# Last cross attention: three PSUM pairs shared by both score passes, one maximum per chunk, and values scaled and rounded two chunks at a time

### What is the reference?

```python
H, hd = NUM_HEADS, HEAD_DIM                      # 16, 16
q = (x @ Wq + bq).reshape(1, B * N, H, hd)
kv = (cond @ Wkv + bkv).reshape(1, -1, 2, H, hd)  # all 12,000 tokens
q = _fq_sym(q * scale, axis=-1)                   # rounded to 127 steps
k = _fq_sym(k, axis=-1)
v = _fq_sym(v, axis=2)                            # one step size per channel over all tokens
attn = softmax(einsum('bhqd,bhkd->bhqk', q, k), axis=-1)
attn = _fq_unsigned(attn, axis=-1)                # rounded to 255 steps of the row's largest
out = einsum('bhqk,bhkd->bqhd', attn, v)
return out.reshape(B, N, C) @ Wp + bp
```

### What was edited?

1. First and second pass share three PSUM pairs (banks 0-1, 2-3, 4-5) in turn. A first pass of chunk g+14 now goes into the pair that the exponential of chunk g has emptied, and so waits for it; a second pass of chunk g+2 goes into the pair of the first pass before, and waits for its maximum.
2. In the steady part the maximum is one VectorE instruction over 1,000 columns and not two over 500.
3. TensorE's order per chunk becomes: both halves of the first pass, both halves of the second pass, transpose, weighing. The transpose of chunk g so stands behind four score matmuls that come after the exponential of g.
4. VectorE takes the maximum before the copy of the chunk, and not after it.
5. ScalarE copies every second chunk's transposed steps (4 of 8, was 5 of 8), VectorE the others.
6. GpSimd scales the values of two chunks in one instruction, and they are rounded two chunks at a time, a quarter of them on VectorE as before.

```diff
-    V_AHEAD, BY_VECTOR = 3, 4
-    VECTOR_COPIES = 1, 4, 6
+    V_AHEAD, BY_SCALAR, BY_VECTOR = 3, 2, 4
...
-        self.score_ps = [P.ps[0:S2, 2 + 2 * r:4 + 2 * r, 0:KC] for r in range(2)]
...
-        self.v_steps = [s.sb(f"v_steps{r}", [KP, self.TILES, 2 * HD]) for r in range(2)]
+        self.v_steps = [s.sb(f"v_steps{r}", [KP, 2 * self.TILES, 2 * HD]) for r in range(2)]
...
-    def first_bank(self, g, k):
-
-        return self.P.ps[0:S2, 2 * (self.turn_of(g) % 2 if g < self.AHEAD else 0) + k, 0:KC]
+    def pair(self, at):
+
+        return self.P.ps[0:S2, 2 * (at % 3):2 * (at % 3) + 2, 0:KC]
+
+    def first_pair(self, g):
+
+        return self.pair(self.turn_of(g) % 2 if g < self.AHEAD else 2 * (g - self.AHEAD) + 2)
+
+    def second_pair(self, g):
+
+        return self.pair(max(0, 2 * g - 1) if g - 2 < self.PAIRS * self.NC - self.AHEAD else 1 + g % 2)
+
+    def maxima_done(self, turns):
+
+        return turns + min(turns, self.AHEAD)
...
-        wait(pe, self.max_done, 2 * self.turn_of(g) + k - (3 if g <= self.AHEAD else 1))
-        self.scores(self.first_bank(g, k), g, k).then_inc(self.first_done, 1)
+        if g < self.AHEAD:
+            wait(pe, self.max_done, 2 * self.turn_of(g) + k - 3)
+        else:
+            pe.wait_ge(self.exp_done, g - self.AHEAD + 1)
+        self.scores(self.first_pair(g)[:, k, :], g, k).then_inc(self.first_done, 1)
...
+            if g >= 3 and g - 3 + self.AHEAD < self.PAIRS * self.NC:
+                pe.wait_ge(self.max_done, self.maxima_done(self.AHEAD + g - 2))
             for k in range(2):
-                last = self.scores(self.score_ps[g % 2][:, k, :], g, k)
+                last = self.scores(self.second_pair(g)[:, k, :], g, k)
...
         for g in range(chunks):
-            turn(g)
             if g + self.AHEAD < chunks:
-                first(g + self.AHEAD, 0)
-            if g + 2 < chunks:
+                for k in range(2):
+                    first(g + self.AHEAD, k)
                 second(g + 2)
+                turn(g)
             else:
-                P.keep_busy(2, 1)
+                turn(g)
+                if g + 2 < chunks:
+                    second(g + 2)
+                else:
+                    P.keep_busy(2, 1)
             if g >= 2 and g % 2 == 0:
                 weigh(g - 2)
                 weigh(g - 1)
-            if g + self.AHEAD < chunks:
-                first(g + self.AHEAD, 1)
...
-        return g % 8 not in self.VECTOR_COPIES and g + self.AHEAD < self.PAIRS * self.NC
+        return g % self.BY_SCALAR == 0 and g + self.AHEAD < self.PAIRS * self.NC
...
+        pool.wait_ge(self.keys.part2_done, 2 * self.keys.SLABS)
+        for w in range(self.PAIRS * self.NC // 2):
+            tiles, p = self.values_of(w)
+            if w >= 2:
+                self.wait_rounded(pool, 2 * (w - 2))
+            nc.gpsimd.tensor_tensor(self.v_steps[w % 2][:], self.keys.v32[:, tiles, p * 2 * HD:(p + 1) * 2 * HD],
+                                    self.keys.row[:, p * 2 * HD:(p + 1) * 2 * HD].unsqueeze(1).broadcast_to([KP, 2 * self.TILES, 2 * HD]), ALU.mult)\
                 .then_inc(self.v_scaled, 1)
+            if w % self.BY_VECTOR != 0:
+                pool.wait_ge(self.v_scaled, w + 1)
+                nc.gpsimd.tensor_scalar(self.v8[:, tiles, p, :], self.v_steps[w % 2][:], ROUND, -ROUND, ALU.add, ALU.add)\
                     .then_inc(self.v8_by_pool, 1)
...
-        for k in range(2):
-            dve.wait_ge(self.first_done, 2 * self.turn_of(g) + k + 1)
-            nc.vector.tensor_reduce(self.largest[:, p % 2, 2 * c + k:2 * c + k + 1], self.first_bank(g, k), X_AXIS, ALU.max).then_inc(self.max_done, 1)
+        if g < self.AHEAD:
+            for k in range(2):
+                dve.wait_ge(self.first_done, 2 * self.turn_of(g) + k + 1)
+                nc.vector.tensor_reduce(self.largest[:, p % 2, 2 * c + k:2 * c + k + 1], self.first_pair(g)[:, k, :], X_AXIS, ALU.max).then_inc(self.max_done, 1)
+        else:
+            dve.wait_ge(self.first_done, 2 * self.turn_of(g) + 2)
+            nc.vector.tensor_reduce(self.largest[:, p % 2, 2 * c:2 * c + 2], self.first_pair(g), X_AXIS, ALU.max).then_inc(self.max_done, 1)
...
         for g in range(chunks):
+            if g + self.AHEAD < chunks:
+                self.maxima(dve, g + self.AHEAD)
             if not self.by_scalar(g):
                 copied(g)
...
             if g + self.V_AHEAD < chunks:
                 rounded_values(g + self.V_AHEAD)
-            if g + self.AHEAD < chunks:
-                self.maxima(dve, g + self.AHEAD)
```

More of the change, by code:

```diff
@@ L1718, in second @@
             if g == 0:
-                pe.wait_ge(self.max_done, 2 * self.AHEAD)
+                pe.wait_ge(self.max_done, self.maxima_done(self.AHEAD))
+            if g >= 3 and g - 3 + self.AHEAD < self.PAIRS * self.NC:
+                pe.wait_ge(self.max_done, self.maxima_done(self.AHEAD + g - 2))
             for k in range(2):
-                last = self.scores(self.score_ps[g % 2][:, k, :], g, k)
+                last = self.scores(self.second_pair(g)[:, k, :], g, k)
             last.then_inc(self.score_done, 1)
@@ L1771, in tensor @@
                 weigh(g - 1)
-            if g + self.AHEAD < chunks:
-                first(g + self.AHEAD, 1)
             if g == chunks - self.NC // 2:
-                pe.wait_ge(self.max_done, 2 * chunks)
+                pe.wait_ge(self.max_done, self.maxima_done(chunks))
                 add_groups(0)
@@ L1809, in exponential @@
             wait(act, self.turn_done, g - 1)
-            nc.scalar.activation(self.steps[g % 2][:, 0:self.CHUNK].rearrange("p (k n) -> p k n", k=2), self.score_ps[g % 2], ACT.Exp, bias=self.bias[:, p % 2:p % 2 + 1],
+            nc.scalar.activation(self.steps[g % 2][:, 0:self.CHUNK].rearrange("p (k n) -> p k n", k=2), self.second_pair(g), ACT.Exp, bias=self.bias[:, p % 2:p % 2 + 1],
                                  scale=self.queries.pair_scale[:, p:p + 1], accum_out=self.sums[:, p, c:c + 1]).then_inc(self.exp_done, 1)
@@ L1822, in by_scalar, with values_of @@
     def by_scalar(self, g):
-        return g % 8 not in self.VECTOR_COPIES and g + self.AHEAD < self.PAIRS * self.NC
+        return g % self.BY_SCALAR == 0 and g + self.AHEAD < self.PAIRS * self.NC
+    def values_of(self, w):
+        p, c = divmod(2 * w, self.NC)
+        return slice(c * self.TILES, (c + 2) * self.TILES), p
     def wait_rounded(self, engine, g):
-        by_vector = g // self.BY_VECTOR + 1
+        by_vector = g // 2 // self.BY_VECTOR + 1
         engine.wait_ge(self.v8_done, by_vector)
-        wait(engine, self.v8_by_pool, g + 1 - by_vector)
+        wait(engine, self.v8_by_pool, g // 2 + 1 - by_vector)
     def gpsimd(self, pool):
@@ L1834, in gpsimd @@
         pool.wait_ge(self.keys.row_ready, 1)
[L1835 to L1840, removed]
+        pool.wait_ge(self.keys.part2_done, 2 * self.keys.SLABS)
[5 more added lines that the diff above has]
+                                    self.keys.row[:, p * 2 * HD:(p + 1) * 2 * HD].unsqueeze(1).broadcast_to([KP, 2 * self.TILES, 2 * HD]), ALU.mult)\
                 .then_inc(self.v_scaled, 1)
-            if g % self.BY_VECTOR != 0:
-                pool.wait_ge(self.v_scaled, g + 1)
-                nc.gpsimd.tensor_scalar(self.v8[:, c * self.TILES:(c + 1) * self.TILES, p, :], self.v_steps[g % 2][:], ROUND, -ROUND, ALU.add, ALU.add)\
+            if w % self.BY_VECTOR != 0:
+                pool.wait_ge(self.v_scaled, w + 1)
+                nc.gpsimd.tensor_scalar(self.v8[:, tiles, p, :], self.v_steps[w % 2][:], ROUND, -ROUND, ALU.add, ALU.add)\
                     .then_inc(self.v8_by_pool, 1)
@@ L1849, in maxima @@
         p, c = divmod(g, self.NC)
-        for k in range(2):
-            dve.wait_ge(self.first_done, 2 * self.turn_of(g) + k + 1)
-            nc.vector.tensor_reduce(self.largest[:, p % 2, 2 * c + k:2 * c + k + 1], self.first_bank(g, k), X_AXIS, ALU.max).then_inc(self.max_done, 1)
+        if g < self.AHEAD:
[5 more added lines that the diff above has]
+            nc.vector.tensor_reduce(self.largest[:, p % 2, 2 * c:2 * c + 2], self.first_pair(g), X_AXIS, ALU.max).then_inc(self.max_done, 1)
         if c == self.NC - 1:
-            dve.wait_ge(self.max_done, 2 * self.turn_of(g) + 2)
+            dve.wait_ge(self.max_done, self.maxima_done(self.turn_of(g) + 1))
             link(nc.vector.tensor_reduce(self.m[:], self.largest[:, p % 2, :], X_AXIS, ALU.max, negate=True))
@@ L1872, in rounded_values @@
         def rounded_values(g):
-            p, c = divmod(g, self.NC)
-            if g % self.BY_VECTOR != 0:
+            w = g // 2
+            if g % 2 or w % self.BY_VECTOR != 0:
                 return
-            dve.wait_ge(self.v_scaled, g + 1)
-            nc.vector.tensor_scalar(self.v8[:, c * self.TILES:(c + 1) * self.TILES, p, :], self.v_steps[g % 2][:], ROUND, -ROUND, ALU.add, ALU.add)\
+            tiles, p = self.values_of(w)
```

(2 more changed lines are left out.)

### Where does the old version spend its time?

How to read it: one execution, slowest core, us unless ns; L and a number is a source line. 1 busy time by engine, 2 the same in 40 slices (tenths; PEclk the granted TensorE clock), 3 DMA queues, 4 the chain that set the end, 5 groups by cost and what they waited for, 6 DMA issues and landing times.

```text
span 647.3 us, 11703 instructions; the slowest of 8 cores (637.8 to 647.3 us)
## 1 busy us (share of the span) xinstructions
PE 588.9 (91%) x4343; PEld 317.0 (49%) x4343; DVE 426.9 (66%) x736; ACT 394.9 (61%) x696; POOL 261.6 (40%) x252
## 2 busy tenths in 40 slices
PE   5987999999999898999999999948899999998897
PEld 2564545464565344444444444423455555555443
DVE  1367555141214349889888888869899999998542
ACT  3235342752543265777777777631899999998731
POOL 2000010000150003445445445535798998899500
PEclk9999897999999699999999999969999999999999
DMA  7963450009921211445455355296344443448103
GB/s 208 281 169 71 115 147 0 2 27 260 216 56 47 83 48 48 143 162 175 140 170 179 126 181 176 87 209 180 97 120 121 120 119 102 121 117 316 53 0 102
DMA packets 51049, 82.51 MB, mean 127 GB/s; under 512 B 5950, under 2 KB 37823, under 8 KB 50994
## 3 DMA queue, kind: packets, MB, share of 16 engines
q1 hardware_dynamic: 50994, 81.77, 44.0%
HBM read 63.27 MB, written 18.49 MB: 126 GB/s over the span
## 4 chain that ended last, share of the span: by engine, by line
PE 43%; DVE 23%; issue 21%; DMA 5%; ACT 4%; POOL 4%; SPq 0%; POOLq 0%; ACTq 0%; DVEq 0%
PE banks L1372 10%; PE banks L1698 10%; PE banks L1730 5%; DVE k_whole L1538 5%; DVE k_scale L1533 4%; DVE x_largest L1852 3%; DVE x_r8T L1866 2%; PE banks L1741 2%; PE banks L623 2%; DVE k_rest L1548 2%; PE banks L628 2%; PE banks L1382 2%; DMA w_down<-in_f_w_down 2%; DVE k_inv L1535 2%; PE banks L637 2%
## 5 line engine op out<-in xcount | busy, mean ns | idle before, releaser
L1372 PE MATMUL banks<-k_wkv,k_ctx 128*125 128x512 f32 x384 | 170.4, 593 | 1.3 <-ACT banks L1435 1.3
L1810 ACT ACTIVATE x_steps<-banks,x_bias,q_pair_scale 112x1000 uint16<-112x1000 f32 x96 | 113.6, 1183 | 27.0 <-DVE x_bias L1859 18.0
L1852 DVE TENSOR_REDUCE x_largest<-banks 112x1 f32<-112x500 f32 x192 | 122.3, 675 | 9.7 <-PE banks L1698 8.6
L1698 PE MATMUL banks<-x_kS,q_qS 96*112 96x500 bf16 x384 | 111.4, 386 | 10.1 <-DMA x_kS<-k_parts 6.6
L1372 PEld LDWEIGHTS banks<-k_wkv,k_ctx 128*125 128x125 f32 x384 | 69.6, 188 | 78.7 <-issue 77.5
L1514 POOL TENSOR_TENSOR k_k<-k_scale,k_whole 125x1536 f32<-125x1536 f32 x16 | 44.9, 2807 | 104.4 <-DVE k_whole L1543 95.4
L1844 POOL TENSOR_SCALAR values<-x_v_steps 125x256 f16<-125x256 f32 x72 | 77.7, 1079 | 6.3
L1839 POOL TENSOR_TENSOR x_v_steps<-values,k_row 125x256 f32<-125x256 f32 x96 | 68.4, 723 | 15.3 <-DVE values L1877 15.3
L1508 POOL TENSOR_TENSOR k_part<-k_rest,k_part 128x750 bf16<-128x750 f32 x32 | 50.1, 1567 | 55.8 <-ACT k_part L1454 55.8
L1698 PEld LDWEIGHTS banks<-x_kS,q_qS 96*112 96x112 bf16 x384 | 42.3, 130 | 37.7 <-DVE x_largest L1852 12.5
L1730 PE MATMUL banks<-ident,x_steps 112*128 112x112 bf16 x768 | 53.3, 212 | 7.8 <-DVE x_r8T L1866 4.6
(11 more groups left out here) (288 smaller groups left out, 871.0 us busy)
## 6 DMA issues: line engine op xcount, KB each, us to landing
x_kS<-k_parts SPq DMA_DIRECT2D x48, 375.0 KB, 3.7
k_parts<-k_part SPq DMA_DIRECT2D x47, 375.0 KB, 3.6
k_ctx<-in_all_ctxT SPq DMA_DIRECT2D x16, 750.0 KB, 5.6
w_in<-in_f_w_in SPq DMA_DIRECT2D x20, 384.0 KB
w_down<-in_f_w_down SPq DMA_DIRECT2D x20, 192.0 KB
w_in<-in_f_w_in SPq DMA_DIRECT2D x10, 352.0 KB
w_in<-in_f_w_in SPq DMA_DIRECT2D x6, 512.0 KB
w_down<-in_f_w_down SPq DMA_DIRECT2D x10, 176.0 KB
```

The costliest lines, as they stand in the source:

```text
L1372: last = nc.tensor.matmul(self.kv_ps[t // 2 % self.PAIR_RING][:, t % 2, :], self.ctx[s % self.CTX_RING][:, c, j * KP:(j + 1) * KP], self.w ...
L1698: return self.P.nc.tensor.matmul(bank, self.queries.qS[:, g // self.NC, :], slot[:, at:at + KC], start=True, stop=True)
L1810: nc.scalar.activation(self.steps[g % 2][:, 0:self.CHUNK].rearrange("p (k n) -> p k n", k=2), self.score_ps[g % 2], ACT.Exp, bias=self.bia ...
L1852: nc.vector.tensor_reduce(self.largest[:, p % 2, 2 * c + k:2 * c + k + 1], self.first_bank(g, k), X_AXIS, ALU.max).then_inc(self.max_done, 1)
```

### What were the times without the change?

| | us |
|---|---|
| median of 3 runs | 660.57 (650.99 to 694.44) |
| profiled execution, own time | 649.04 |
| its slowest core's span (core 1) | 647.3 |
| spans of the 8 cores | 637.8 to 647.3 |
| this attention's exponentials, first to last start | 455.1 to 609.0 |

### What happened to the run time?

The kernel now needs 1.0% more time.

The changed kernel is slower: 1.0104 times the kernel before, with a 95% interval of 1.0062 to 1.0147 (medians 656.4 us after and 655.8 us before; a few executions in which cores ran at a lower clock pull both medians up, and the ratio leaves them out).

What follows compares the result with a forecast made beforehand. No one engine alone, or the loop between them, was taken to set the pace; engine savings against a loop of 1.60 to 1.65 us per chunk summed to -2 to +2 us, giving 659 us, range 645 to 674.

Steps and rivals of the forecast that it cites:

- The work of the engines: In the stage, per chunk: VectorE saves 0.07 to 0.15 us but copies 0.08 more, ScalarE saves 0.07, GpSimd gets lighter.
- it ends as idle time: In the steady chunks TensorE idles for the exponential and the savings end as slack, -2 to +2 us over some 82 chunks.
- the length of that loop: Exponential, four score matmuls, transpose, ScalarE's copy, next exponential: 3.2 to 3.3 us for two chunks, 1.60 to 1.65 per chunk.
- four hand-overs: Waits between the links of the new loop, 0.03 to 0.05 us each, added to 3.09 us of work.
- The 0.82 us for four score matmuls: TensorE's first and second pass in the new loop, taken as 1.01 us less 0.19 waited.
- the pace of before: Exponentials of the old stage start 1.62 us apart over 96 chunks; the new loop was claimed to be about as fast.
- the bound of before: In the old stage TensorE, VectorE and ScalarE are each busy over 90%, so no one engine alone sets the pace.
- The other side: Second pass waits for the maximum before it, 0.15 us more per chunk, 674 us; slower by over 2% had chance 0.20.

### Why the prediction of no change was wrong, and the kernel is 1% slower

**The main cause.** In the kernel before, TensorE's own instructions for two chunks of 1,000 keys, eight score matmuls, two transposes and two weighings, go round in 3.08 us. The change made TensorE wait in every such round, which now takes 3.34 us. Two chains of nearly the same length stand side by side. In the first, with three PSUM pairs for both passes the first pass of a chunk waits for an exponential, and the second pass, the transpose, ScalarE's copy and the exponential two chunks on follow it one by one, 3.31 us by itself. The second is first pass, 1.19 us maximum, VectorE's copy behind it, transpose, weighing and the next first pass, 3.34 us. That both bind was shown by shortening them: with ScalarE's copy cut from 0.54 to 0.36 us two chunks still took 3.34 us, with the maximum cut from 1.19 to 0.68 us 3.31, and with both cut 3.12, where the chain of waits is TensorE alone. With VectorE's copy cut from 0.61 to 0.38 us they took 3.31. The stage from the first to the last exponential went from 153.9 to 159.5 us by the change, and was 149.0 us with both chains cut.

**What stays open.** How the loss divides between the parts of the change is shown for two of them only. With ScalarE's old share of the copies put back (5 of 8 in place of 4) the stage took 157.1 us on the four cores whose clock stayed up, 2.4 of the 5.6 us less; with both engine orders put back it took 4 us more. No run kept the old PSUM banks under the new order, or put back the two maxima of 500 columns.

**The sum of it.** Per 12 chunks, two-chunk rounds cost 6 x (3.34 - 3.08) = 1.56 us more. What the 12 chunks take beside such rounds, the longer steps where the chain of waits goes mostly over VectorE, costs 19.84 - 6 x 3.08 = 1.36 us before and 20.64 - 6 x 3.34 = 0.60 us after, 0.76 less. What is left, 0.80 us per 12 chunks, makes 5.5 us over 82 steady chunks; 5.6 were measured in the stage and 6.8 (1.04%) in the kernel. After the change the 0.60 us are the bias, one step of 2.64 us in place of 2.03 in 12 chunks; with the bias moved behind the copy the stage took 156.4 us, 3.1 less. The 1.36 us of before hold one pause that comes once and is gone after the change: where VectorE takes the sums of the first half, two steps are 2.12 and 1.97 us in place of 1.48 and 1.83, 0.8 us in all.

**Right in the prediction.** The work of the engines does get less: VectorE's maximum takes 1,194 ns where 1.20 us was forecast, and in the same 20 us of the stage VectorE is busy 17.2 us against 18.8, ScalarE 17.3 against 18.6, GpSimd 15.8 against 18.6. And it ends as idle time, since the new order closes a loop from one exponential over four score matmuls, transpose and copy to the exponential two chunks later.

**Wrong: the length of that loop.** It was given as 3.09 us of work and four hand-overs of 0.03 to 0.05, 3.2 to 3.3 us in all and 1.60 to 1.65 per chunk. By itself it is 3.31, and the second chain, over the maximum and VectorE's copy, which the sum left out, makes it 3.34, 1.67 per chunk. The term that was mis-sized is the exponential's hand-over to TensorE: an accumulator read of 0.19 us follows the exponential and ends 0.09 us after it, and the first pass starts 0.14 to 0.15 us later, 0.24 us from the exponential's end to the matmul against the 0.03 to 0.05 assumed. The copy gives about 0.1 of it back, because the exponential starts 0.44 us after the copy's start and not 0.53. The 0.82 us for four score matmuls, 1.01 less a wait of 0.19, were a misreading: the wait was a weight load's, and with no such wait the four take 1.03. It cost the sum little, since the transposes start before the last of them ends: both together take 1.42 us against the 1.38 added up.

**Wrong: the pace of before.** The forecast was 659 us, 0.2% under the 660.6 known then, on the ground that the loop has about the pace of before; the kernel came out 1.0% slower. The loop was set beside 1.62 us per chunk, the mean of the 96 exponentials. That mean has the last chunks in it, which run without a first pass at 1.36 us, and the long steps at each bias. The steady part ran at 19.84 / 12 = 1.65 us, and two-chunk rounds of TensorE alone at 3.08. The loop belonged beside the 3.08: then the prediction's own 3.2 to 3.3 give a loss of 0.1 to 0.2 us per round, against which only the longer steps could gain.

**Wrong: the bound of before.** Busy shares above 90% on three engines were read as "no one engine alone". The chain of waits names TensorE alone for 10.8 us on end (499.79 to 510.56) and for 8.1 and 4.6 us in two other stretches. Between them it goes over VectorE's copy, rounding and maximum, to a first pass that waits for this maximum at 486.42:

```profile
485.49 0.20 DVE values L1877
485.69 0.60 DVE x_largest L1852
```

With VectorE's copies halved in the kernel before, the common steps of 1.60, 1.48 and 1.69 us did not move and only the long ones became shorter, so that a saving on VectorE's copies shows only there.

**The other side.** The prediction named the tie of the second pass to the maximum before it as its strongest way to slower, at 674 us (its 0.15 us per chunk over 82 chunks would make 673), through chunks where rounding, copy and bias meet. That is not how the time was lost: the longer steps cost 0.76 us less per 12 chunks than before. The tie is there in every round, but in the changed kernel it only delays a weight load by 0.18 us, which the matmuls hide; the maximum binds through VectorE's copy behind it. With both engine orders put back the tie did bind, in a chain of 3.31 us over VectorE's copy and maximum; the stage took 163.5 us. With the transpose alone moved ahead of the second pass, it waited for VectorE's copy, and the kernel took 1.0446 times the time of before (1.0307 to 1.0585).

The Trainium skill, page Perfetto Trace Analysis, section Optimization Strategy, says that a gap which repeats on the engine that should be saturated can mean too few PSUM or SBUF buffers for the next tile. The trace agrees: after the change TensorE's matmuls stand for 0.20 us before the first pass, again in every such round, until the exponential has read the pair that comes next.

### What carries over to other kernels?

When a change lets two stages share one pool of buffers, write down the shortest full round of every chain that the sharing closes, with hand-overs as the trace has them from end to start, and compare it with the round of the engine that binds now, not with the mean step of the stage. Price what lies outside the common rounds by itself. Two chains of the same length hide each other: cutting one shows nothing, so cut both before calling either harmless. Where three engines are each busy over 90%, the chain of waits over a few microseconds says which one binds, the busy shares do not. A weight load that waits is not yet a matmul that waits: look at whether the matmuls behind it take longer.

### What did the runs show of the hardware?

The profile gives the step of a loop to 0.01 us: in the changed kernel the exponentials start 1.31 and 2.03 us apart over and over, on cores 0, 2, 3 and 4 alike.

Not expected was a fall of the clock at the end of the first passes. There, with nothing else to do, TensorE waits 1.71 us for VectorE's copy, which stands behind the last maximum and bias. The timeline of core 0 shows the wait, and the table of windows three stretches about it (busy us of PE, PEld, DVE, ACT, POOL, then the granted clock):

```profile
590.64 0.55 PE L1745 MATMUL banks<-ident,x_steps 112*128 112x112 bf16 x8 [1.71 <-DVE x_r8T L1893]
```

```profile
584.00:588.00 4.00, 3.98 (x59) 2.30 (x50) 3.48 (x4) 3.65 (x7) 3.91 (x3) 1.00 1.00 332
588.00:592.00 4.00, 2.23 (x37) 1.38 (x36) 2.86 (x6) 2.56 (x5) 3.91 (x4) 1.00 0.97 347
592.00:596.00 4.00, 3.99 (x41) 2.31 (x42) 1.25 (x2) 3.06 (x5) 2.51 (x2) 0.55 0.82 301
```

From full clock it falls to 0.55, close to the lower of its two levels (1.2 of 2.4 GHz), and the eight transposes of a chunk take 0.91 us against 0.55. All eight cores have this wait of 1.70 or 1.71 us. On three of them (0, 1 and 6) the stage took 161.5 us against 159.5, and on core 4, where the clock came back sooner, 160.4; on the other four the eight transposes kept their 0.55 us, and core 2 shows a clock of 1.00 all through. With the bias behind the copy this wait is 1.09 us, the clock stayed up behind it on all eight cores, and the stage took 156.4 to 157.2 us. What decides it between the cores no run here settles.
